# A transformer block on one core: fronts and tails of later batches turned by DMA, and a rearranged schedule of the first batch

**Trace summary.** The page is one execution under the profiler, slowest core; times in us unless marked ns, Lnnn a source line. Parts: engine busy times, 40 slices in busy tenths (PEclk is TensorE's granted clock), DMA queues, the critical chain, the costliest instruction groups (busy, mean ns, idle before and its releaser), DMA issues.

```text
span 2021.3 us, 27209 instructions
## 1 busy us (share of the span) xinstructions
PE 1936.3 (96%) x11006; PEld 843.9 (42%) x11006; DVE 945.5 (47%) x1446; ACT 731.5 (36%) x892; POOL 494.1 (24%) x582
## 2 busy tenths in 40 slices
PE   6688799999999999999999999999999999999998
PEld 4212455333335545433334545533333554444443
DVE  6785554755334553465532654375533452121122
ACT  4168422144554432224453522214454432311211
POOL 7678578000122420000021530000012241000013
PEclk8799899999999999999999999999999999999999
DMA  6776577322123562211132464212212244212323
GB/s 236 245 251 229 198 258 262 128 84 84 74 84 121 185 210 96 89 63 64 64 115 95 152 236 143 96 42 84 84 74 112 98 167 157 84 53 86 133 85 123
DMA packets 95273, 264.90 MB, mean 131 GB/s; under 512 B 11296, under 2 KB 49440, under 8 KB 86560
## 3 DMA queue, kind: packets, MB, share of 16 engines
q1 hardware_dynamic: 95136, 263.06, 36.9%
HBM read 181.10 MB, written 81.92 MB: 130 GB/s over the span
## 4 chain that ended last, share of the span: by engine, by line
PE 81%; DVE 6%; POOL 5%; DMA 2%; issue 2%; ACT 2%; SPq 1%; POOLq 0%; DVEq 0%; ACTq 0%
PE ps L1051 32%; PE ps L1062 29%; PE ps L930 6%; PE ps L832 3%; PE ps L916 3%; PE ps L880 3%; POOL xres L738 2%; PE ps L848 1%; PE ps L972 1%; PE ps L811 1%; DVE mpart L1361 1%; POOL wso L755 1%; PE ps L987 1%; DVE mpart L1357 1%; DVE ht L1317 1%
## 5 line engine op out<-in xcount | busy, mean ns | idle before, releaser
L1051 PE MATMUL ps<-ht,wring 128*128 128x512 f16 x3072 | 694.9, 380 | 4.6 <-DMA wring<-scr_w 4.6
L1062 PE MATMUL ps<-wring,hid 128*128 128x512 f16 x3072 | 695.4, 379 | 0.0
L1051 PEld LDWEIGHTS ps<-ht,wring 128*128 128x128 f16 x3072 | 293.4, 98 | 380.0 <-issue 53.5
L1062 PEld LDWEIGHTS ps<-wring,hid 128*128 128x128 f16 x3072 | 286.8, 98 | 387.6 <-issue 68.3
L1164 ACT ACTIVATE p<-ps 128x1024 f32<-128x1024 f32 x256 | 259.1, 1024 | 328.4 <-PE ps L916 327.6
L1357 DVE TENSOR_REDUCE mpart<-ps 128x2 f32<-128x1024 f32 x218 | 266.0, 1225 | 194.8 <-PE ps L880 193.9
L1496 DVE TENSOR_TENSOR hid<-act,hid 128x512 f16<-128x512 f32 x128 | 99.1, 774 | 342.5 <-ACT hid L1216 342.2
L1215 ACT ACTIVATE act<-ps,b 128x512 f32<-128x512 f32 x128 | 87.7, 685 | 347.1 <-PE ps L1051 347.1
L725 POOL TENSOR_TENSOR vare_y<-mv_y,eps 128x1 f32<-128x1 f32 x32 | 6.1, 190 | 706.4 <-DVE mv_y L1311 706.4
L1515 DVE SCALAR_TENSOR_TENSOR zt<-ps,tvs,zt 128x512 f32<-128x512 f32 x128 | 95.4, 745 | 171.2 <-PE ps L1062 171.2
L930 PE MATMUL ps<-p,v 128*32 128x512 f32 x1024 | 137.2, 608 | 0.5 <-ACT p L1164 0.4
(11 more groups left out here) (141 smaller groups left out, 1615.9 us busy)
## 6 DMA issues: line engine op xcount, KB each, us to landing
wring<-scr_w SPq DMA_DIRECT2D x63, 1024.0 KB, 5.9
scr_w<-wso SPq DMA_DIRECT2D x36, 512.0 KB, 7.3
xa<-in_x SPq DMA_DIRECT2D x32, 512.0 KB, 4.8
xres<-in_x SPq DMA_DIRECT2D x32, 512.0 KB, 4.2
scr_x<-xres SPq DMA_DIRECT2D x32, 512.0 KB, 2.7
scr_z<-zt SPq DMA_DIRECT2D x32, 512.0 KB, 2.7
zt<-scr_z SPq DMA_DIRECT2D x32, 512.0 KB, 4.2
x1b<-scr_x SPq DMA_DIRECT2D x32, 512.0 KB, 4.1
```

The source lines that it names most:

```text
L1051: last = pe.matmul(dst, wring[:, slot, c, w, f % 2 * P:(f % 2 + 1) * P], ht[a][:, c, half * BANK:(half + 1) * BANK], start=third == 0 and ...
L1062: last = pe.matmul(dst, hid[a][:, c, t * P:(t + 1) * P], wring[:, 2 * dh:2 * dh + 2, c, w, :], start=c == 0 and i == 0, stop=c == DC - 1 a ...
```

**Starting point.**

| what | before |
|---|---|
| median of three runs | 2025.2 us |
| the profiled execution: its own time, its span | 2022.97 us, 2021.3 us |
| TensorE busy | 1936.3 us (96%) |
| VectorE, ScalarE, GpSimd busy | 945.5, 731.5, 494.1 us |
| mean granted TensorE clock | 0.987 |
| DMA | 264.9 MB, mean 131 GB/s |
| first expert matmul starts | 240.5 us |

**Reference program.**

```python
# x: (4, 1024, 1024) f32; 8 heads of 16; 3 experts of 1024 x 1024 x 1024, two of them used per batch
x = x + layernorm(attention(layernorm(x)) @ Wo.T + bo)          # softmax over 1024 keys
h = layernorm(x)
ratio  = mean(|h[:, 307:, :]|) / mean(|h[:, :307, :]|)          # one number per batch
scores = softmax(concat(h, ratio) @ gate_w + gate_b)
top_val, top_idx = top_k(scores, 2)                             # weights of each row; experts by row 0
moe = sum(top_val[i] * expert[top_idx[:, 0, i]](h))             # tanh, gelu or silu MLP
x = x + layernorm(moe)
```

**Change tried.** Batches 2 and 3: x is normalised to f16 halves in rows (`xrow`), and two DMA transposes per tile, issued from SyncE, write them to `xt`. Batches 1 to 3: the same with h (`hrow`, then `ht`). The front of batch 1 and all of batch 0 are still turned by TensorE. VectorE now normalises the tile in f32 as well, and ScalarE writes the high half straight from the f32 tile. The slots of these steps are moved, and so are the loads of some expert weights in these batches. In batch 0 no split of weights is saved or loaded in slots 20 to 30 (`QUIET`); those of that stretch go at slot 31. The scores start at slot 35 rather than 39, the maxima's stores come at the slot of their join, 22 pairs rather than 26 are left after slot 77, the late splits have other slots, `FIRST` is 239 rather than 244, and the dummy matmuls late in batch 0 (`keep_busy`) are 3 rather than 2 per step and 28 rather than 16 at the end.

```diff
-FIRST = 244
+FIRST = 239
-WIDE = 26
+WIDE = 22
@@ bare_plan
-    first = 39
+    first = 35
...
-        mturn=table((30, 46, 62, 79)), mlow=table((31, 47, 63, 83)),
-        mstore=table((31, 47, 63, 83)),
+        mturn=table((29, 45, 61, 78)), mlow=table((29, 45, 61, 81)),
+        mstore=table((29, 45, 61, 81)),
@@
+def turned_by_matmul(slots):
+    return dict(stats=table(slots), norm=moved(slots, 2), turn=moved(slots, 4), high=moved(slots, 4), low=moved(slots, 5))
+def turned_by_dma(slots):
+    return dict(stats=table(slots), high=moved(slots, 3), norm=moved(slots, 3), low=moved(slots, 4), turn=moved(slots, 5))
+FIRST_BESIDE = beside_plan(front=turned_by_matmul((2, 5, 8, 11, 18, 21, 24, 27)), qk=(17, 18, 33, 34),
...
+                           heads=(106, 112, 118, 124, 148, 152, 156, 160), hlags=(2, 3, 5, 6),
+                           hidden=(142, 146, 150, 154, 158, 162, 166, 170), glags=(2, 3, 4, 8), sums=179, onward=183)
+BESIDE = beside_plan(front=turned_by_dma((0, 3, 6, 9, 17, 20, 23, 26)), qk=(20, 21, 36, 37),
...
+                     hidden=(142, 146, 150, 154, 158, 162, 166, 170), glags=(2, 3, 4, 8), sums=179, onward=183)
@@
+QUIET = (20, 31)
...
+    SAVE_SLOT.setdefault(QUIET[1] if QUIET[0] <= K < QUIET[1] else K, []).append(n)
...
+        LOAD_SLOT.setdefault(QUIET[1] if QUIET[0] <= K < QUIET[1] else K, []).append(n + 2)
@@ SyncE
+        def turn_x(b, t):
+            sp.wait_ge(front_lo, b * TT + t + 1)
...
+            for a in range(2):
+                sp.dma_start_transpose(xt[a][:, :, t % 4 * P:(t % 4 + 1) * P], x_row(t, a)).then_inc(x_turned[t], 16)
+        def turn_h(b, t):
+            sp.wait_ge(tail_lo, b * TT + t + 1)
...
+            for a in range(2):
+                sp.dma_start_transpose(ht[a][:, :, t * P:(t + 1) * P], hrow[:, t % 2, a, :]).then_inc(h_turned[t], 16)
@@ TensorE
-            if k in s.turn:
+            if b < 2 and k in s.turn:
                 front_tile(b, s.turn[k])
...
-            if k in s.hturn:
-                tail_tile(b, s.hturn[k])
+            if b == 0 and k in s.hturn:
+                tail_tile(s.hturn[k])
...
+            if b:
+                pe.wait_ge(h_turned[t], b * 32)
+            else:
+                pe.wait_ge(tail_lo, t + 1)
@@ ScalarE
+        def row_high(b, t):
...
+            normalise("x", b, t, x_row(t, 0), xa[:, t % 3, :]).then_inc(front_hi, 1)
+        def hrow_high(b, t):
...
+            normalise("x1", b, t, hrow[:, t % 2, 0, :], xres[:, t % 4, :]).then_inc(tail_hi, 1)
@@ VectorE
+        def row_low(b, t):
...
+            nc.vector.tensor_tensor(x_row(t, 1), xa[:, t % 3, :], x_row(t, 0), ALU.subtract).then_inc(front_lo, 1)
+        def hrow_normal(b, t):
...
+            nc.vector.tensor_scalar(xres[:, t % 4, :], xres[:, t % 4, :], mv["x1"][:, t, 0:1], rstd["x1"][:, t:t + 1],
+                                    ALU.subtract, ALU.mult).then_inc(tail_norm, 1)
+        def hrow_low(b, t):
...
+            nc.vector.tensor_tensor(hrow[:, t % 2, 1, :], xres[:, t % 4, :], hrow[:, t % 2, 0, :], ALU.subtract
+                                    ).then_inc(tail_lo, 1)
```

More of the change, by code:

```diff
@@ L105, in bare_plan @@
 def bare_plan():
-    half = NPROD // 2
-    v, v_evac = {11: ((0, 0, NPROD),), 12: ((1, 0, NPROD),)}, {12: (0,), 13: (1,)}
+    half, part = NPROD // 2, NPROD // 4
+    v, v_evac = {}, {}
     qk = {7: ((0, 0, NPROD),), 8: ((1, 0, NPROD),), 11: ((2, 0, NPROD),)}
[L110 to L116, removed]
-    first = 39
-    pairs = (77, 78, 80, 82, 86, 90, 91, 94, 95, 98, 102, 103, 109, 110, 114, 116, 119, 123, 124, 128, 131, 133, 138, 142, 144, 146)
-    exps = (78, 80, 83, 86, 88, 91, 93, 95, 98, 100, 103, 108, 111, 113, 116, 118, 120, 126, 128, 130, 135, 137, 141, 144, 146, 148)
-    steps = (83, 92, 96, 99, 107, 111, 117, 121, 129, 134, 139, 147, 152)
+    qk_evac = {8: 0, 9: 1, 12: 2, 23: 3}
+    for i in range(4):
+        qk[19 + i] = ((3, i * part, (i + 1) * part),)
+    for u in range(TT):
+        k = 13 + 2 * u + (4 if u > 2 else 0)
+        v[k], v[k + 1], v_evac[k + 2] = ((u, 0, half),), ((u, half, NPROD),), (u,)
+    first = 35
+    pairs = (77, 82, 83, 88, 89, 93, 94, 100, 104, 105, 109, 113, 114, 117, 120, 122, 125, 126, 132, 133, 137, 140)
+    exps = (78, 83, 86, 89, 91, 94, 100, 103, 105, 108, 110, 115, 117, 119, 122, 124, 128, 131, 135, 137, 140, 145)
+    steps = (86, 95, 98, 106, 111, 118, 122, 127, 134, 140, 147)
     return Plan(
@@ L124, in bare_plan @@
         maxima={13 + i: i for i in range(MAXIMA)}, join=table((29, 45, 61, 77)),
-        mturn=table((30, 46, 62, 79)), mlow=table((31, 47, 63, 83)),
-        mstore=table((31, 47, 63, 83)),
+        mturn=table((29, 45, 61, 78)), mlow=table((29, 45, 61, 81)),
+        mstore=table((29, 45, 61, 81)),
         scores=table((*range(first, 77), *pairs)), exps=table((*range(first, 77), *exps)),
         values=table((*range(first + 3, 77, 2), 77, *steps)),
-        copy=table((56, 72, 110, 156)), back=table((57, 73, 115, 157)),
@@ L130, in bare_plan @@
[L130 to L141, removed]
+        copy=table((52, 68, 102, 149)), back=table((53, 69, 109, 152)),
@@ new lines, in bare_plan @@
+        hout=table((54, 70, 111, 153)), heads=table((77, 85, 97, 138, 155, 156, 171, 178)),
+        heads_high=table((77, 88, 99, 142, 158, 161, 172, 179)), heads_low=table((78, 89, 100, 142, 158, 161, 174, 180)),
+        project=table((79, 90, 101, 143, 161, 164, 175, 181)), y_evac=table((82, 93, 116, 147, 164, 174, 181, 192)),
+        y_fin=table((94, 105, 139, 155, 171, 181, 191, 201)), y_norm=table((97, 112, 142, 158, 173, 183, 193, 204)),
+        resid=table((107, 123, 150, 166, 176, 186, 196, 206)), x1=table((113, 128, 155, 171, 189, 198, 204, 213)),
@@ new lines, in bare_plan, with beside_plan @@
+        x1_fin=table((121, 137, 173, 183, 193, 203, 211, 217)), hnorm=table((126, 147, 176, 188, 196, 206, 215, 220)),
+        hturn=table((129, 149, 179, 193, 204, 210, 218, 224)), hhigh=table((133, 153, 181, 198, 209, 213, 223, 227)),
+        hlow=table((135, 159, 187, 201, 211, 216, 225, 230)), habs=table((151, 155, 186, 200, 211, 218, 225, 229)),
+        gate=table((157, 167, 189, 206, 214, 220, 228, 232)), sums=234, order=237, onward=236)
+def beside_plan(front, qk, v, maxima, scores, heads, hlags, hidden, glags, sums, onward):
@@ L146, in beside_plan @@
     return Plan(
-        stats=table(front), norm=moved(front, lags[0]), turn=moved(front, lags[1]), high=moved(front, lags[2]),
-        low=moved(front, lags[3]), qk={k: ((n, 0, NPROD),) for n, k in enumerate(qk)}, qk_evac=moved(qk, 1),
+        **front, qk={k: ((n, 0, NPROD),) for n, k in enumerate(qk)}, qk_evac=moved(qk, 1),
         v={k: tuple((u, 0, NPROD) for u in us) for k, us in v.items()}, v_evac=v,
@@ L154, in beside_plan @@
         y_fin=moved(heads, hlags[1]), y_norm=moved(heads, hlags[2]), resid=moved(heads, hlags[2]),
-        x1=moved(heads, hlags[3]), x1_fin=moved(heads, hlags[3]), hnorm=table(hidden), hturn=moved(hidden, glags[0]),
-        hhigh=moved(hidden, glags[1]), hlow=moved(hidden, glags[1]), habs=moved(hidden, glags[1]),
-        gate=moved(hidden, glags[2]), sums=sums, order=sums + 4, onward=onward)
+        x1=moved(heads, hlags[3]), x1_fin=moved(heads, hlags[3]), hhigh=table(hidden), hnorm=moved(hidden, glags[0]),
@@ L160 @@
+        hlow=moved(hidden, glags[1]), habs=moved(hidden, glags[1]), hturn=moved(hidden, glags[2]),
+        gate=moved(hidden, glags[3]), sums=sums, order=sums + 4, onward=onward)
 BARE = bare_plan()
[L161 to L164, removed]
+def turned_by_matmul(slots):
+    return dict(stats=table(slots), norm=moved(slots, 2), turn=moved(slots, 4), high=moved(slots, 4), low=moved(slots, 5))
@@ new lines, in turned_by_dma @@
+def turned_by_dma(slots):
+    return dict(stats=table(slots), high=moved(slots, 3), norm=moved(slots, 3), low=moved(slots, 4), turn=moved(slots, 5))
+FIRST_BESIDE = beside_plan(front=turned_by_matmul((2, 5, 8, 11, 18, 21, 24, 27)), qk=(17, 18, 33, 34),
+                           v={19: (0, 1), 20: (2, 3), 35: (4, 5), 36: (6, 7)}, maxima=40, scores=64,
+                           heads=(106, 112, 118, 124, 148, 152, 156, 160), hlags=(2, 3, 5, 6),
+                           hidden=(142, 146, 150, 154, 158, 162, 166, 170), glags=(2, 3, 4, 8), sums=179, onward=183)
@@ L167 @@
+BESIDE = beside_plan(front=turned_by_dma((0, 3, 6, 9, 17, 20, 23, 26)), qk=(20, 21, 36, 37),
+                     v={22: (0, 1), 23: (2, 3), 38: (4, 5), 39: (6, 7)}, maxima=43, scores=67,
+                     heads=(109, 115, 121, 127, 148, 152, 156, 160), hlags=(2, 3, 5, 6),
+                     hidden=(142, 146, 150, 154, 158, 162, 166, 170), glags=(2, 3, 4, 8), sums=179, onward=183)
 PLACE = ((4, 0, 1, 4), (0, 1, 2, 3))
 NSPLIT = 48
-SPLIT_SLOT = {(9, 10, 12)[n] if n < 3 else 13 + 64 * (n - 3) // 18 if n < 21 else (77, 85, 94, 105, 121, 132, 148)[n - 21] if n < 28
```

(197 more changed lines are left out.)

**Estimate beforehand.** The prediction took TensorE to bound the kernel from the first expert matmul on: 2025 - 41.6 (removed transposes) + 3 (exposed waits) - 7 (batch 0) gave about 1979 us, with a range of 1962 to 2000 us.

**After the run.** About level: a run takes 0.46% less time than it did.

The kernel takes 2015.51 us after the change (median of five runs, 2013.6 to 2019.34) against 2026.02 us before (five runs, 2024.0 to 2027.62): the ratio is 0.9954, with a 95% interval of 0.9942 to 0.9965 (the two medians alone give 0.9948). It is faster, by about 10 us and not by the 46 us of the forecast. The profiled execution of after took 2019.34 us and is the slowest of its five, that of before 2022.97 us; so the two traces differ by 3.7 us only, and each is read stage by stage, not by its end.

What follows compares the result with a forecast made beforehand.

Steps and rivals of the forecast that it cites:

- TensorE bounds the kernel in the expert stage: From the first expert matmul on, TensorE's expert matmuls have no idle time before them, so work leaving its queue shortens the time.
- The removed transposes are worth 41.6 us: Tails of batches 1 to 3: 192 transposes busy 25.0 us; fronts of batches 2 and 3: 128, 16.6 us.
- About 3 us of waiting are exposed: Ends of the fronts and tails: 3 us exposed from the 80 DMA transposes that replace TensorE's.
- The rival: Two fronts, three tails: slow DMA transposes make TensorE wait about 12 us each, 60 us lost, about 2037 us; slower 0.13.
- Batch 0 gives back 7 us: Batch 0: clear queue and stores no longer behind saves of splits, less later GpSimd work and held-back splits, gain 7 us.
- the 5 us forecast for it: Batch 0, store of the first maxima, 6.19 us against a median of 1.4 us: a clear queue gives back about 5 us.

**Why the prediction was wrong.**

The forecast was about 1979 us, 46 us faster; measured were 2015.51 against 2026.02 us. **The main cause is that the waits which the turning by DMA brings were priced at 3 us and cost over 20.** With the gate's matmuls (the first readers of transposed h) three slots of the schedule later, and one placing of k (its load from HBM into the layout of the scores) moved behind the next transposes in SyncE's queue, the kernel took 2000.05 us, 15.5 us less, with the transposes still made by DMA.

- *TensorE bounds the kernel in the expert stage, and what leaves its stream leaves the time.* Right. With those waits removed by the moves just named, the stretch from the first expert matmul was 1752.3 us against 1780.8 before.
- *The removed transposes are worth 41.6 us, their busy time by line.* The mechanism was right, the term too large. In the trace before, eight transposes of this kind show 1.04 us busy, but the next matmul starts 0.87 us after their start:

```profile
254.28 1.04 PE L811 MATMUL ps<-ident,xa 128*128 128x128 f32 x8
255.15 5.34 PE L1051 MATMUL ps<-ht,wring 128*128 128x512 f16 x24
```

  Forty groups at 0.87 us are 34.8 us. Between the trace before and that of the kernel with the waits removed, both with a mean clock of 1.00 there, TensorE's busy time fell by 1759.31 - 1725.10 = 34.2 us.
- *About 3 us of waiting are exposed, at the ends of fronts (where x is normalised and turned) and tails (the same with h).* This step failed, and it is the largest miss. After the change TensorE waited 13.2 us at the gates for transposed h, and 7.1 us in the fronts of batches 2 and 3 for ScalarE, which stood behind a transpose that stood behind a placing in SyncE's queue. Some old waits went, so that its idle time grew by 17.0 us; and behind the gaps it ran at 1.2 GHz for a while: its busy time was 1730.81 us, against 1725.10 us for the same matmuls with the waits removed, 5.7 us more. The clock accounts for most of that: busy time times the missing share of the clock, summed over stretches of 4 us, is 6.4 us in the trace after and 1.5 us with the waits removed. Of the 34.2 us, 34.2 - 17.0 - 5.7 = 11.5 us are left, which is how much shorter the stretch is (1780.8 - 1769.3 us).
- *The rival: each tile takes over 10 us and TensorE waits 12 us at the end of each front and tail.* It has the right place, not the size: the longest single wait was 3.7 us, and a transpose landed in a median of 3.1 to 3.6 us.
- *Batch 0 gives back 7 us.* Failed. With only batch 0 rearranged the kernel took 2025.56 us, a ratio to before of 0.9991 (0.9977 to 1.0005), so at most about 5 us and most likely 2 or less. The clear queue did bring the placing of the first row maxima forward: with the saves and loads of splits at their own slots it came at 82.7 us, with the quiet stretch at 77.8 us, which is the 5 us forecast for it. But the second maxima were stored at 104.2 and 104.6 us, as they were at 105.0 us before the change. The later start of the experts in the trace after (248.3 against 240.5 us) is no cost of the plan either: the kernel with the gates three slots later has the same batch 0 and started them at 241.8 us.

The three misses add up to 34 of the 36.5 us between forecast and measurement: 17.0 + 5.7 - 3 = 19.7 us of waits and clock, 41.6 - 34.2 = 7.4 us of transposes, and the 7 us of batch 0, of which the experiment shows little or nothing.

The chain of waits after the change shows how a gate came to wait (start us, us, what; tail of batch 2):

```profile
1159.33 3.99 DMA out<-zt
1163.38 0.32 SPq L655
1163.74 1.24 SPq L529
1165.03 5.98 DMA ht<-hrow
1171.01 0.05 issue
1171.05 0.76 PE ps L1048 x24
```

Before a transpose, SyncE issues the load of an earlier partial sum, which waits for the store of an output tile; then come two transposes, 1.24 and 3.07 us to issue here, of which the second lands 6 us after its issue began. From 1163.7 to 1171.0 us that is 7.3 us in itself, and the gate stood only four slots behind the transpose's slot, about 8 us (gates are four slots apart, and the next one starts 7.7 us later). The prediction set the landing of one transfer against the spacing of tiles; what counts is the sum of queue, issue and landing against the distance to the first reader.

Why the lead in batch 0 is lost before the second store was not isolated. In the trace after, SyncE waited there for GpSimd's splits; without the quiet stretch it waited for VectorE's maxima; it reached the store at the same time. VectorE had the second maxima ready at 102.8 us after the change, 104.2 us without the quiet stretch and 105.0 us before it, so the earlier placing of the first maxima had brought them forward by 2.2 us at most, and SyncE's queue held them until 104.6 us.

The Trainium skill (Advanced Engine Details and Errata, X-Bar Transpose) says that "TRN2 transpose DMAs are as fast as regular DMAs". For one transfer the trace does not bear this out: 256 KB of transposed h took a median of 3.4 us to landing, beside 3.0 us for a plain store of 512 KB and 2.4 us for one of 128 KB in the same trace. The sustained rate of transposes was not measured.

**What to carry to other kernels.**

When work moves from a full engine to DMA, price the latency chain, not the transfer alone: what stands ahead in the issuing queue, the issue, the landing, and the distance to the first reader on the full engine. An engine that recycles a buffer read by the transfer waits too, and everything behind it in its order with it. Take the gain of removed instructions from the starts of their followers, since summed busy time counts overlaps twice.

**What the runs showed of the hardware.**

A DMA transpose of a 128 x 1024 f16 tile takes SyncE a median of 1.3 us to issue (1.2 to 3.1 us), where most plain issues in the same listings take 0.3 to 0.6 us. The 80 of them raised the count of packets from 95,273 to 179,752, the new ones all but entirely under 512 bytes:

```profile
DMA packets 179752, 285.85 MB, mean 142 GB/s; under 512 B 95776, under 2 KB 133920, under 8 KB 171040
```

That is 84,479 / 80 = 1056 packets each. And TensorE's clock fell to 1.2 GHz right behind two short idle gaps, of 1.5 and 1.8 us with 7.3 us of work between them, and stayed there while the engine was busy again (0.63 on average from 688 to 692 us); in other places it fell behind one gap of 2.7, 3.3 or 3.7 us. The length of the gaps alone does not decide it: in the tail of batch 2, gaps of 1.1, 2.2 and 2.6 us came within 22 us, and the clock stayed at 1.00:

```profile
1140.00:1170.00 30.00, 24.35 (x174) 1.00 0.83 238
1170.00:1200.00 30.00, 28.95 (x178) 1.00 0.75 249
```
